# A four-layer graph network with experts: filling matmuls left out around turns, routings and expert waits

### What is the reference?

```python
edge_index = jnp.stack([src, dst])
x = x + _L0_gnn_ref(_layernorm(x), edge_index, ...)   # 3 rounds of 4-head attention along edges
x = x + _L0_ffn_ref(_layernorm(x), ...)               # 8 experts, top 2 for each node
x = x + _L1_gnn_ref(_layernorm(x), ...)               # graph attention, 4 heads
x = x + _L1_ffn_ref(_layernorm(x), ...)               # 8 experts, top 2 for each node
x = x + _L2_gnn_ref(_layernorm(x), edge_index, ...)   # graph attention, 8 heads, norm
x = x + _L2_ffn_ref(_layernorm(x), ...)               # 8 experts, the same top 2 for all nodes, norm
x = x + _L3_gnn_ref(_layernorm(x), edge_index, ...)   # two linear maps, normalised adjacency
x = x + _L3_ffn_ref(_layernorm(x), ...)               # 8 experts, top 2 for each node

# the experts of layer 0
gate_logits = xf @ Wg + bg
top_w, top_i = jax.lax.top_k(gate_logits, TOP_K)
top_w = jax.nn.softmax(top_w, axis=-1)
w_dense = jnp.sum(jax.nn.one_hot(top_i, E, dtype=xf.dtype) * top_w[..., None], axis=1)
for e in range(E):
    h = jax.nn.gelu(xf @ W1[e] + b1[e], approximate=False)
    out = out + w_dense[:, e:e + 1] * (h @ W2[e] + b2[e])
```

### Which lines change?

All calls of `keep_warm` from the turn ahead of the first routing on are left out, but those within the attention of the graph layers. That is 398 calls, or 796 matmuls. The count at `turn` falls back to its default of 0; nothing else is touched.

```diff
@@ -762,7 +762,6 @@
             attention(20 * (LAYERS - 1), T * (LAYERS - 1), 4, 64, True)
 
             def route(k, n):
-                keep_warm(PS[:, 7, 0:128], 5)
                 pe.wait_ge(xt_ready, 2 * n + 2)
                 pe.wait_ge(in_small, 64)
                 for t in range(T):
@@ -795,7 +794,6 @@
                 hid = HID3 if name == "l3" else HID01
                 n1 = 682 if name == "l3" else 1024
 
-                keep_warm(PS[:, 3, 0:128], 12)
                 pe.wait_ge(selected, q + 1)
                 pe.wait_ge(route_consts, 11)
                 pe.matmul(G0[0:R, 0:T * 8], before[:, :], SEL[:, :, :].rearrange("p t e -> p (t e)"),
@@ -809,7 +807,6 @@
                     for t in range(T):
                         last = pe.transpose(H5[0][0:EXPERTS, t, 0:R], WD[:, t, :], ident[0:R, 0:R])
                     last.then_inc(wt_ready, 1)
-                keep_warm(PS[:, 3, 0:128], 20)
                 pe.wait_ge(wt_done, q + 1 if name != "l3" else 4)
                 pe.wait_ge(blocks_known, q + 1)
                 for t in range(T):
@@ -904,7 +901,7 @@
 
                 token_blocks(pe, block_of_tokens)
 
-            turn(Z, TURN["l0f"], ln_out, LN["l0f"] + 1, 30)
+            turn(Z, TURN["l0f"], ln_out, LN["l0f"] + 1)
             route(0, TURN["l0f"])
             turn_counts()
             sparse_experts("l0")
@@ -943,23 +940,22 @@
                 pe.wait_ge(es_done, esbase + heads)
                 attention(UNITS[name], TILES[name], heads, dh, False)
 
-            turn(Z, TURN["l1g"], ln_out, LN["l1g"] + 1, 40)
+            turn(Z, TURN["l1g"], ln_out, LN["l1g"] + 1)
             gat("l1", TURN["l1g"], GQK[:, 0, :, :], 112, 12, 15, 0)
 
-            turn(Z, TURN["l1f"], ln_out, LN["l1f"] + 1, 24)
+            turn(Z, TURN["l1f"], ln_out, LN["l1f"] + 1)
             route(1, TURN["l1f"])
             sparse_experts("l1")
 
-            turn(Z, TURN["l2g"], ln_out, LN["l2g"] + 1, 40)
+            turn(Z, TURN["l2g"], ln_out, LN["l2g"] + 1)
             gat("l2", TURN["l2g"], GQK[:, 1, :, :], 144, 14, 20, 4)
 
-            turn(Z, TURN["l2f"], ln_out, LN["l2f"] + 1, 64)
+            turn(Z, TURN["l2f"], ln_out, LN["l2f"] + 1)
             route(2, TURN["l2f"])
             pe.wait_ge(logits_sb, 1)
             for t in range(T):
                 last = pe.matmul(G0[0:R, 0:8], mean_of[:, :], LG[:, t, :], start=(t == 0), stop=(t == T - 1))
             last.then_inc(mean_logits, 1)
-            keep_warm(PS[:, 3, 0:128], 30)
             for s in range(2):
                 experts(s)
             pe.wait_ge(routed, 3)
@@ -979,7 +975,7 @@
             last.then_inc(deg_ready, 1)
 
 
-            turn(Z, TURN["l3g"], ln_out, LN["l3g"] + 1, 30)
+            turn(Z, TURN["l3g"], ln_out, LN["l3g"] + 1)
             pe.wait_ge(xt_ready, 2 * TURN["l3g"] + 2)
             pe.wait_ge(in_graph_w, 160)
             for m in range(KC):
@@ -1007,7 +1003,7 @@
                                      start=(s == 0), stop=(s == T - 1))
                 last.then_inc(mixed, 1)
 
-            turn(Z, TURN["l3f"], ln_out, LN["l3f"] + 1, 24)
+            turn(Z, TURN["l3f"], ln_out, LN["l3f"] + 1)
             route(3, TURN["l3f"])
             sparse_experts("l3")
```

### Where does the old version spend its time?

One profiled execution on the slowest core, in us unless ns is written; L12 is line 12 of the kernel. 1 busy time (PEld: TensorE's weight loads), 2 busy tenths in 40 slices (PEclk: granted clock), 3 DMA queues, 4 the chain that ended last, 5 costly groups with the idle time before them and its releaser, 6 DMA issues.

```text
span 1297.9 us, 21865 instructions
## 1 busy us (share of the span) xinstructions
PE 1150.4 (89%) x7972; PEld 993.7 (77%) x7972; DVE 598.3 (46%) x1774; ACT 404.0 (31%) x961; POOL 236.1 (18%) x202
## 2 busy tenths in 40 slices
PE   9999889999989999676889999776679989899995
PEld 9898566767889999465789999565568767788884
DVE  8998562626442003399651002347762334522223
ACT  0001552726433332133214442165621011122220
POOL 2000300000030003087340003045520010300003
PEclk9999999999989999787779999876669979899998
DMA  6000000000058994000048995000001000567772
GB/s 177 1 1 1 33 2 33 0 0 9 2 202 300 322 319 157 17 1 1 1 168 291 323 326 187 7 1 1 2 1 66 1 17 1 207 237 251 271 262 89
DMA packets 40985, 139.09 MB, mean 107 GB/s; under 512 B 9465, under 2 KB 24057, under 8 KB 29907
## 3 DMA queue, kind: packets, MB, share of 16 engines
q1 hardware_dynamic: 31744, 124.28, 27.3%
q0 software_dynamic: 9168, 13.83, 3.7%
HBM read 125.42 MB, written 12.61 MB: 106 GB/s over the span
## 4 chain that ended last, share of the span: by engine, by line
PE 70%; DVE 16%; POOL 4%; issue 4%; DMA 3%; ACT 2%; SPq 0%; POOLq 0%; DVEq 0%; ACTq 0%
PE PS L878 15%; PE PS L899 11%; PE PS L673 7%; PE PS L622 6%; PE PS L637 6%; PE PS L614 6%; PE PS L687 4%; PE PS L663 3%; POOL VS L539 2%; DVE KT L1688 2%; PE PS L741 2%; DVE WA L1343 2%; DMA slot_results<-row_space 1%; PE PS L826 1%; DVE WB L1334 1%
## 5 line engine op out<-in xcount | busy, mean ns | idle before, releaser
L878 PE MATMUL PS<-XB,WA 128*128 128x128 f32 (+1 forms) x1904 | 237.0, 283 | 3.3 <-ACT XB L1128 1.3
L878 PEld LDWEIGHTS PS<-XB,WA 128*128 128x128 f32 (+1 forms) x1904 | 228.0, 190 | 14.8 <-issue 8.0
L622 PE MATMUL PS<-ident 128*128 128x128 f32 x1236 | 170.3, 301 | 5.3 <-POOL ident L464 2.2
L899 PE MATMUL PS<-WB,HT 128*128 128x256 f32 x748 | 173.5, 382 | 0.0
L622 PEld LDWEIGHTS PS<-ident 128*128 128x128 f32 x1236 | 163.7, 216 | 9.4 <-issue 4.6
L899 PEld LDWEIGHTS PS<-WB,HT 128*128 128x128 f32 x748 | 136.7, 190 | 21.7 <-issue 5.8
L673 PE MATMUL PS<-ident,WB 125*125 125x125 f32 x600 | 110.5, 323 | 37.8 <-DVE WA L1343 24.7
L673 PEld LDWEIGHTS PS<-ident,WB 125*125 125x125 f32 x600 | 89.2, 220 | 55.8 <-issue 47.3
L1143 ACT ACTIVATE HT<-PS,WA 128x128 f32<-128x128 f32 x272 | 85.2, 365 | 144.9 <-PE PS L878 144.9
L1050 ACT ACTIVATE WB<-WB,nmx 125x625 f32<-125x625 f32 x120 | 97.6, 813 | 105.1 <-DVE nmx L1337 75.6
L1636 DVE COPY row_space<-PS 128x256 f32<-128x256 f32 x45 | 19.1, 424 | 240.1 <-PE PS L899 240.1
(11 more groups left out here) (289 smaller groups left out, 1352.6 us busy)
## 6 DMA issues: line engine op xcount, KB each, us to landing
WB<-in_l_w SPq DMA_DIRECT2D x34, 1024.0 KB
WA<-in_l_w SPq DMA_DIRECT2D x17, 1364.0 KB, 6.2
WA<-in_l_w SPq DMA_DIRECT2D x17, 1030.0 KB, 5.3
WA<-in_l_w SPq DMA_DIRECT2D x17, 1028.0 KB, 5.7
WB<-in_l_w SPq DMA_DIRECT2D x17, 640.0 KB
slot_results<-row_space SPq DMA_DIRECT2D x45, 128.0 KB, 5.5
row_space<-slot_rows SPq DMA_DIRECT2D x42, 128.0 KB, 2.1
slot_rows<-KT SPq DMA_DIRECT2D x1, 2176.0 KB, 22.7
```

Of the source, the lines that this page charges most:

```text
L622: pe.matmul(bank, ident[:, :], ident[:, :], start=True, stop=True)
L878: last = pe.matmul(HB[j % 2][0:w, k * SLOTS:(k + 1) * SLOTS], WA[s][:, f * n1 + at:f * n1 + at + w], XB[:, s, f, :], start=(f == 0), stop= ...
L899: last = pe.matmul(YB[:, 0:D], HT[0:w, m, 0:SLOTS], WB[s][0:w, m * D:(m + 1) * D], start=(m == 0), stop=(m == len(hid) - 1))
```

### How long did it take before?

| what | value |
|---|---|
| time, median of 3 runs | 1301.06 us (1296.77 to 1303.55) |
| the profiled execution: its time, its span | 1299.66 us, 1297.9 us |
| TensorE matmuls busy | 1150.4 us (89%), 7972 |
| VectorE busy | 598.3 us (46%) |
| ScalarE busy | 404.0 us (31%) |
| GpSimd busy | 236.1 us (18%) |
| filling matmuls (L622) busy | 170.3 us, 1236 of them, 301 ns each |
| chain that ended last: TensorE, VectorE | 70%, 16% of the span |
| filling matmuls on that chain | 6.2% of the span |
| mean granted TensorE clock | 0.91 of full speed |

### Faster or slower?

The edit cost 1.4% of the run time.

The changed kernel takes 1315.79 us (median of 4 runs, 1313.74 to 1323.6) against 1298.91 us (4 runs, 1293.97 to 1303.55): a ratio of 1.0142, interval 1.0083 to 1.02. It is slower, by 16.9 us between the medians; its profiled execution has a span of 1313.3 us against 1297.9, 15.4 us longer.

The account below looks back on a forecast made before the run. VectorE was taken to set the waits in which TensorE's fillings stand. Low-clock costs of some 23 us, say 18.5 after what hides behind VectorE, against 6.5 us gained make +12 us: 1313 us, range 1302 to 1323.

Parts of the forecast that it names:

- The turns, 1.1 us each: Ten transposes of a normalised input: five turns lose their warmth at about 1.1 us each, 5.5 us.
- The routing matmuls, about 2 us each: Matmuls behind the turn ahead of the experts: four routings slower by about 2 us each, 8 us.
- The prediction's way to the other side: Short routing matmuls don't feel the clock, partly cold first blocks lose nothing more; removed waits win, ending at 1295 us.
- The wide matmuls, 2.5 us at two places: Behind the second-to-last turn and behind the dense layer's routing: wide matmuls lose 2.5 us each.
- The last layer's gathers and first block, 3 us: Last layer's experts: gathers and first block lose 3 us after the newly idle stretches.
- The turned counts, 2 us: The turned counts lose about 2 us to the low clock.
- What the change gives back, 6.5 us: Fillings that outlast their waits: removing them takes 1, 2, 1 and 2.5 us off the path, 6.5 us.
- The 1 us at layer 2's turn: Longest filling on the chain, 16.81 us: granted 1 us of gain, since at most about 3 us are free.
- the 2 us at layer 3's: Second of the fillings on the chain that were granted a gain: 2 us from leaving it out.
- The 2.5 us for the rest: All remaining fillings together, beyond the three granted gains singly: 2.5 us of gain.
- The two turns behind idle time, no change: Two turns already follow idle time in the kernel before, so nothing changes there.
- what hides behind VectorE: Deduction from the summed costs of the low clock: some 23 us, less those that hide, say 18.5 us.

### Why was the prediction right?

The main cause: TensorE resumed cold. Without filling matmuls it sat idle in the waits for normalised inputs and for routing results, its granted clock was at the lower of its two levels when the data came (0.50, or 1.2 GHz, between 990 and 1005 us, where it had been 1.00), and the work behind each wait ran at about half pace until the clock had risen again. Five stretches behind a turn, all on the path that sets the end, took 134.0 us instead of 114.2. Against these 19.7 us stand 4.1 us of waits that the fillings had overrun. The profiled executions differ by 15.4 us, the medians by 16.9. With the five fillings ahead of those turns put back alone the kernel took 1303.95 us against 1299.82 (ratio 1.0027), so these five by themselves hold off most of the loss; with only the turn fillings left out it took 1309.66 us, so the fillings behind the turns by themselves hold off a part of the same loss. The Trainium skill, "TensorE: Matmul & The Clock Gate", section "Part 1: The HAM clock gate", says that the low clock is the default state and that activity releases it; this trace agrees, with ten transposes at 2.35 us behind idle time and 1.23 to 1.29 us behind fillings.

The prediction spoke of a clock that idle stretches lower. That is so at three of the five places: ahead of layer 0's experts, for one, the changed kernel's clock was 1.00 when TensorE went idle and 0.50 when the turn began. At the other two, ahead of layer 2's experts and of layer 3's graph block, the clock was at 0.50 in the kernel before as well when the filling began. In layer 3 it was so though TensorE was busy without a break (1040 to 1044 us, with matmuls of one column). At these two places the filling raised the clock, and without it the clock was still at 0.50 when the turn began.

- **The direction and the size.** 1313 us was predicted, 12 us more than the 1301.06 us known then, in a range of 1302 to 1323. Measured were 1315.79 us, 16.9 more than the 1298.91 us of the kernel before.
- **The turns, 1.1 us each.** Right: 1.29 to 2.35 us at layer 1's experts, and alike at the other four.
- **The routing matmuls, about 2 us each.** Right, though their price was an estimate from the turns: they took 4.37 us for 2.25 in each of the four routings. The prediction's way to the other side, that matmuls with 8 columns don't feel the clock, fell with it. Part of this loss is shared: with the five calls inside each routing kept and the turn fillings out they took 2.25 us (2.45 in the last). The turn's loss stays in that kernel, and it came to a ratio of 1.0069.
- **The wide matmuls, 2.5 us at two places.** Right at the first place: layer 3's first came to 7.13 us for 4.58. The next ones took 0.8 us more (7.57 for 6.79), but that is not clear of the spread: in the other three kernels that keep the filling ahead of this turn they took 6.06 to 7.54 us. Too much at the second: layer 2's dense experts took 11.2 us to their second matmuls for 10.0 and so lost only 1.2 us, since before they had waited there, between their halves, for a transfer and then ScalarE (1.02 us of idle time).
- **The last layer's gathers and first block, 3 us.** The whole stretch from the turn lost 4.4 us; less 3.0 up to the end of its routing matmuls, 1.4 are left, about half. Its first block had run partly at half pace before as well (7.26 us, and 7.15 after).
- **The turned counts, 2 us.** About half right, and hidden by chance: from them to the ranks it took 9.0 us in both profiles. But in the profile of the kernel before the clock had fallen to 0.50 in the middle of these matmuls (354 to 356 us) and fifteen of them took 3.43 us. Three other kernels that keep the fillings in the routing took 8.0 us, the one with only the turn fillings back 9.1. So the loss is 1 us, and the 19.7 us above miss it.
- **What the change gives back, 6.5 us.** Too much: 4.1 us. The 1 us at layer 2's turn was right (0.9), the 2 us at layer 3's was a little low (2.7), the 1 us ahead of layer 0's was 0.5. The 2.5 us for the rest were not there, since the other turns came behind idle time of their own and the fillings in the routings filled a wait for the copied input (0.78 us) almost as long as they were. That shorter fillings get this back without the loss is shown by a kernel with three of them cut to about the wait: its three waits shrank by 3.7 us, and it took 1296.79 us against 1299.82, ratio 0.9966.
- **The two turns behind idle time, no change.** Right: 2.34 to 2.35 us at layer 1's graph block. That their fillings had merely ended too early was shown by making them longer: the kernel then took 1292.58 us against 1299.82, ratio 0.9944.

The costs were set 1.2 us too low (18.5 for 19.7) and the gain 2.4 us too high (6.5 for 4.1), which makes the 3.4 us between the forecast of 12 and the 15.4 of the traces, but for 0.2. That the costs came so near is partly luck. The prediction's terms add up to 23.5 us, and it took off about 5 for what hides behind VectorE, without saying where. In these two profiles the terms that came out smaller were the counts (2 us less), the last layer's gathers and first block (1.6) and the dense experts (1.3, hidden by a transfer and ScalarE); and two writes that landed 2.7 us sooner, which no term foresaw, lowered the total as well.

### What carries over to other kernels?

A filling matmul has no price while the next input is missing, and it is paid back behind the wait: here some 2.6 to 5 us for each chain of turn, routing and wide matmuls. It has to last to about the moment the data come. Ended 6 to 8 us early it did nothing for the turn; ended 0.2 to 1.6 us early it still gave full pace (1.29 us); each microsecond beyond the data was lost one for one at the three places that were tried. So fit its length to the wait that the trace shows, place by place. In a profile, look for the granted clock of the stretch behind a wait and the mean of one operation there against the same operation elsewhere, and not at the share of busy time, which fell here while the kernel became slower.

### What was not expected of the hardware?

- With the five filling calls of a routing kept behind a turn that itself ran cold (2.35 us), the routing matmuls ran at full pace (2.25 us; 2.45 in the last layer), though the calls stand in a wait of only 0.78 us for a copy; without them the same matmuls stayed at half pace through all of 4.37 us.
- The routing matmuls, with 8 columns, doubled like the wide ones. Their weight loads went along: in the group of this line a load took 189 ns in the median before and 332 ns after, at the low clock.
- The write of the last expert block of layer 0, which the next graph block waits for, landed in 7.71 us before and in 5.80 us after (layer 1: 5.91 and 5.08). It was 5.65 us with only the turn fillings back, 7.32 us with only those out and 7.49 us with three of them shorter, which looks as if it went with the fillings inside the routings. But the kernel with two longer turn fillings keeps those too, and there it landed in 5.7 us (layer 1: 4.9). So the fillings don't decide it. Some 2.7 us of the changed kernel's loss are hidden by this in the profiled execution; what causes it stays open, since no run was made on it.
